# Order of the set-up steps, clearing of the key buffers and number of dummy transposes in the front of a macaron kernel

**Profile.** How to read it: one execution, slowest core, us unless ns; L and a number is a source line. 1 busy time by engine, 2 the same in 40 slices (tenths; PEclk the granted TensorE clock), 3 DMA queues, 4 the chain that set the end, 5 groups by cost and what they waited for, 6 DMA issues and landing times.

```text
span 213.6 us, 7006 instructions; the slowest of 8 cores (210.5 to 213.6 us)
## 1 busy us (share of the span) xinstructions
PE 200.3 (94%) x1813; PEld 168.4 (79%) x1813; DVE 155.7 (73%) x434; ACT 124.2 (58%) x303; POOL 107.7 (50%) x172
## 2 busy tenths in 40 slices
PE   5769999999999999999999999999997999999982
PEld 5669798878889877979689797978876797688762
DVE  3758897789888887858796785666966677666453
ACT  4437866547479764858566555768553565555421
POOL 3652735545727953666645744755264523634400
PEclk9999999999999999999999999999999999999999
DMA  4883000004998978886995968668495967653001
GB/s 119 236 213 90 2 2 3 2 0 98 236 225 189 225 173 194 185 193 166 201 213 127 229 132 197 150 149 193 108 224 123 240 138 159 153 131 77 5 3 48
DMA packets 18722, 29.63 MB, mean 139 GB/s; under 512 B 2666, under 2 KB 14460, under 8 KB 18556
## 3 DMA queue, kind: packets, MB, share of 16 engines
q1 hardware_dynamic: 18536, 29.12, 59.1%
q10 hardware_dynamic: 148, 0.07, 0.1%
HBM read 3.49 MB, written 0.52 MB: 19 GB/s over the span
## 4 chain that ended last, share of the span: by engine, by line
PE 73%; DMA 9%; issue 6%; DVE 5%; SPq 3%; POOL 2%; ACT 1%; DVEq 0%; POOLq 0%; ACTq 0%
PE bank L972 12%; PE bank L931 8%; PE bank L957 7%; PE bank L958 6%; PE bank L1015 6%; DMA qk_parts<-halves_of 5%; PE bank L915 4%; DMA alpha_b<-in_L_ffn_alpha 4%; PE bank L916 3%; PE bank L917 3%; PE bank L990 3%; PE bank L943 2%; PE bank L1033 2%; PE bank L548 2%; PE bank L1034 2%
## 5 line engine op out<-in xcount | busy, mean ns | idle before, releaser
L1227 POOL TENSOR_TENSOR key_sums<-w_raw 128x256 f32<-128x256 f32 x62 | 45.0, 735 | 41.6 <-ACT w_raw L1096 40.7
L1148 DVE TENSOR_REDUCE nm<-bank 128x2 fp32r<-128x512 f32 x64 | 43.9, 686 | 16.6 <-PE bank L931 13.9
L1096 ACT ACTIVATE w_raw<-bank 128x512 f32<-128x512 f32 x64 | 37.0, 594 | 28.0 <-PE bank L958 26.1
L1221 POOL TENSOR_TENSOR halves_of<-k_sum,halves_of 128x256 fp32r<-128x256 f32 x32 | 23.4, 734 | 26.4 <-ACT halves_of L1111 26.3
L957 PE MATMUL bank<-qk_parts 128*128 128x256 f32 x128 | 33.7, 292 | 0.0
L972 PE MATMUL bank<-w_raw,v 128*32 128x256 f32 x512 | 32.4, 381 | 0.2
L958 PE MATMUL bank<-qk_parts 128*128 128x256 f32 x128 | 32.5, 282 | 0.0
L931 PE MATMUL bank<-qk_parts 128*128 128x256 f32 x128 | 28.2, 302 | 2.0 <-DMA qk_parts<-halves_of 1.5
L1104 ACT CAST qk_parts<-bank 1x256 fp32r<-1x256 f32 x64 | 23.2, 362 | 10.0 <-PE bank L943 8.3
L957 PEld LDWEIGHTS bank<-qk_parts 128*128 128x128 f32 x128 | 24.2, 189 | 2.8 <-issue 2.1
L931 PEld LDWEIGHTS bank<-qk_parts 128*128 128x128 f32 x128 | 19.6, 189 | 6.8 <-issue 5.5
(11 more groups left out here) (152 smaller groups left out, 405.5 us busy)
## 6 DMA issues: line engine op xcount, KB each, us to landing
qk_parts<-halves_of SPq DMA_DIRECT2D x64, 256.0 KB, 3.9
qk_parts<-halves_of SPq DMA_DIRECT2D x64, 128.0 KB, 3.7
w_raw<-in_L_attn_W_qkv SPq DMA_DIRECT2D x1, 1536.0 KB, 11.9
wout<-in_L_attn_W_out SPq DMA_DIRECT2D x8, 64.0 KB
out<-x SPq DMA_DIRECT2D x4, 128.0 KB, 2.4
x<-in_x SPq DMA_DIRECT2D x1, 384.0 KB, 5.2
w_raw<-in_L_attn_w_qkv SPq DMA_DIRECT2D x1, 192.0 KB, 4.2
x<-in_x SPq DMA_DIRECT2D x1, 128.0 KB, 2.1
```

Source lines behind the costliest of these rows:

```text
L1096: eng.activation(p1[:, t.exp_at, par, :, :], halves(S_BANK[par], S), ACT.Exp, scale=ATTN1_SCALE).then_inc(q["exp_ready"], 1)
L1148: eng.tensor_reduce(nm1[:, t.slot, :, M_ROW[par]], halves(MAX_BANK, S), AX_X, ALU.max, negate=True).then_inc(q["max_ready"], 1)
L1221: eng.tensor_tensor(k_lo[:, t.at], k_sum[:, t.slot, :], k_hi[:, t.at].bitcast(F32), ALU.subtract).then_inc(q["k_lo_ready"], 1)
L1227: eng.tensor_tensor(key_sums[:, t.n // 2 % 2, 2 * (t.n % 2) + par, :], p1[:, t.exp_at, par, 0, :], p1[:, t.exp_at, par, 1, :], ALU.add).th ...
```

**Old kernel.**

- time, median of 3 runs: 216.39 us (215.56 to 216.76)
- the profiled execution: 215.16 us, span 213.6 us on the slowest core
- spans of the 8 cores: 210.5 to 213.6 us
- TensorE busy: 200.3 us, 94% of the span
- VectorE, ScalarE, GpSimd busy: 155.7, 124.2, 107.7 us
- granted TensorE clock: 0.996 to 1.000 by core
- chain that ended last: TensorE 73%, DMA 9%, issue 6%, VectorE 5%

**Reference program.**

```
x = x + 0.5 * rwkv_ffn(layernorm(x))       # stage A: r = sigmoid(xr W_r^T), k = relu(xk W_k^T)^2, r * (k W_v^T)
x = x + attention0(layernorm(x))           # stage B: one softmax over width 128, w_qkv, w_proj, b_proj
x = x + 0.5 * rwkv_ffn(layernorm(x))       # stage C
x = x + 0.5 * ternary_ffn(layernorm(x))    # stage D: w_ternary from a threshold 0.7 * mean|w|, times alpha
x = x + attention1(layernorm(x))           # stage E, pairs n0..n31: 16 heads of 64, position added to the keys
x = x + 0.5 * ternary_ffn(layernorm(x))    # the last stage, b0..b3
# x: (32, 256, 128) float32
```

**Patch.** On TensorE, `attn0_w` moves from before A0.values to behind A1.turn, `tern_sum` from before A2.turn to behind it, and A1.keys now runs between them. The dummies, two before, become five behind A0.turn, four behind A0.gates and three behind A0.values. ScalarE and VectorE follow with `attn0_w` behind A1.turned, and `tern_abs` behind A0.branch and A2.normalise. The first half of the key buffer is cleared by GpSimd at once behind its constants, ahead of its first deviation; the second half by ScalarE, which writes a constant input scaled by a column of the identity, so that the row of ones comes out with it.

```diff
 pe="""
-    A0.turn warm.2 A0.keys A0.gates setup.attn0_w A0.values A1.turn setup.tern_sum A2.turn A1.keys A2.keys
+    A0.turn warm.5 A0.keys A0.gates warm.4 A0.values warm.3 A1.turn setup.attn0_w A1.keys A2.turn setup.tern_sum
+    A2.keys
     A1.gates A1.values A3.turn A2.gates A2.values B0.turn A3.keys B0.queries setup.tern_turn B0.values B0.scores
 act="""
-    A0.turned A0.relu A0.square A0.gate setup.attn0_w A1.turned A2.turned A1.relu A1.square A2.relu A2.square
+    A0.turned A0.relu A0.square A0.gate A1.turned setup.attn0_w A2.turned A1.relu A1.square A2.relu A2.square
 dve="""
     A0.stats A0.moments A0.normalise setup.first_w A1.stats A1.moments A2.stats A3.stats A2.moments A3.moments
-    A1.normalise setup.tern_abs A0.branch A2.normalise A0.update B0.stats A3.normalise B0.moments setup.tern_w
+    A1.normalise A0.branch A2.normalise setup.tern_abs A0.update B0.stats A3.normalise B0.moments setup.tern_w
 pool="""
-    A0.deviation setup.zeros0 A1.deviation A2.deviation A3.deviation setup.zeros1 B0.deviation B1.deviation
+    A0.deviation A1.deviation A2.deviation A3.deviation B0.deviation B1.deviation
...
 # setup_pool, behind the other constants
             pool.memset(xT[:, :, 0:1], 0.0).then_inc(u["consts_ready"], 1)
-
-        def zeros_pool(par):
-            def run(pool):
-                pool.memset(k_ones[:, par].bitcast(F32), 0.0).then_inc(u["k_zeroed"], 1)
-                pool.wait_ge(u["k_zeroed"], 2 * par + 1)
-                row = M_ROW[par]
-                pool.memset(k_ones[row:row + 1, par].bitcast(F32), 1.0).then_inc(u["k_zeroed"], 1)
-                pool.wait_ge(u["k_zeroed"], 2 * par + 2)
-            return run
+            row = M_ROW[0]
+            pool.memset(k_ones[:, 0].bitcast(F32), 0.0).then_inc(u["k_zeroed"], 1)
+            pool.wait_ge(u["k_zeroed"], 1)
+            pool.memset(k_ones[row:row + 1, 0].bitcast(F32), 1.0).then_inc(u["k_zeroed"], 1)
+            pool.wait_ge(u["k_zeroed"], 2)
...
 # zeros_act
             act.copy(ident_r[:, :], ident[:, :]).then_inc(u["ident_rounded"], 1)
+            row = M_ROW[1]
+            act.activation(k_ones[:, 1].rearrange("p i (h c) -> p i h c", c=P),
+                           ones[:, :].unsqueeze(1).unsqueeze(1).to_broadcast([P, SLOTS, J, P]), ACT.Copy,
+                           scale=ident[:, row:row + 1]).then_inc(u["k_selected"], 1)
...
 # both places that wait for the buffers (TensorE and SyncE)
-                    eng.wait_ge(u["k_zeroed"], 4)
+                    eng.wait_ge(u["k_zeroed"], 2)
+                    eng.wait_ge(u["k_selected"], 1)
```

More of the change, by code:

```diff
@@ L301, in macaron_kernel @@
                           "btern_ready bqkv_T_ready bqk_ready bv_rows_ready bout_ready "
-                          "w1_hi w1_lo attn1_zeroed ident_rounded k_zeroed")
+                          "w1_hi w1_lo attn1_zeroed ident_rounded k_zeroed k_selected")
         xin_v = x_in.rearrange("b (p j) c -> p b (j c)", j=J)
@@ L1280, in macaron_kernel @@
                               **{f"w1_lo{i}": w1_rest(i) for i in range(PIECES)}),
-                     pool=dict(btern=late_setup_pool, zeros0=zeros_pool(0), zeros1=zeros_pool(1),
+                     pool=dict(btern=late_setup_pool,
                                **{f"w1_lo{i}": w1_rest(i) for i in range(PIECES)}))
```

**Forecast.** TensorE was taken as the bound, all but full from about 14 us. Waits of 2.18 us less 1.33 us of dummies and 0.15 us leftover give 0.7 us: 216.39 - 0.7 = 215.7 us, within 214.6 to 216.8 us.

**After the run.** About level: a run takes 0.41% more time than it did.

The changed kernel took 217.11 us (median of 20 runs) beside 216.34 us of the kernel before (20 runs): ratio 1.0041, 95% interval 1.0023 to 1.0059. It is slower by 0.4%, where 0.3% faster was forecast. Ratios and the means over executions leave out those in which the cores of one die ran over 1% longer at a lower clock. The profiled execution took 217.22 us, with spans of 212.9 to 215.7 us on the eight cores and a granted clock of 0.998 to 1.000.

What follows compares the result with a forecast made beforehand.

Steps and rivals of the forecast that it cites:

- The waits at the front of TensorE: TensorE after A0's gates: waits of 1.15, 0.66 and 0.37 us, 2.18 us together, with useful work covering the row-sum wait.
- The head start: First 20 us on TensorE: 2.18 us of waits less 1.33 us of dummies, less 0.15 us, so 0.7 us.
- The waits of 2.18 us: TensorE after A0's gates: projection weight 1.15 us, ternary row sum 0.66 us, normalised block 0.37 us.
- 1.33 us: Cost on TensorE of seven dummies of 0.19 us each put behind A0.gates.
- 0.15 us had been put down: TensorE at the front: estimated leftover wait, taken off the 0.85 us gain.
- The move of the key buffer's clearing: GpSimd and ScalarE early: the 0.95 us clear lay in idle time and both had room, so no gain.
- Most of the head start would last to the end: TensorE busy 9.43 of 10 us from 25 to 35 us, so most of 0.7 us should last.
- The dummies would cost at most their own time: TensorE front: seven dummies cost 1.33 us; three more behind A0.turn fall where it waits for the copy anyway.
- The way to the slower side: Early clears delay A0, VectorE gives back the rest, ten dummies (1.9 us) partly pure cost: 217.6 us; slower 0.15.

**Why the prediction was wrong.**

The main cause of the slowdown of 0.4% is where GpSimd's instructions stand in their list. GpSimd pauses 0.34 us at its 65th or 66th record, whichever instruction that is. The change takes four instructions (two clears, two waits) out of its list ahead of that point, and the pause moves from a bias addition onto the power operation that block C0's normalisation waits for. With four tiny clears of an unused tile put back on GpSimd, and nothing else altered, the changed kernel went from 1.0041 to 0.9976 of the time before, and the span of its cores, on the mean of all executions, from 214.0 to 211.9 us. The clearing of the key buffers by itself, in the old order and with the old dummies, had 213.1 us, the kernel before 211.9 us.

The time of the slowest core shows only part of this. In 38 of 50 executions of the kernel before, one core or more had a granted clock of 0.992 or less and took 214.0 us on the mean, where cores at 0.995 or more took 211.5 us; of the changed kernel these were 2 of 19 executions. So the mean core lost 2.1 us, 1.0%, and the slowest core 0.4%. What makes such cores more frequent in the kernel before stays open.

Point by point:

- The waits at the front of TensorE would be covered. Right: the 1.15, 0.66 and 0.37 us are gone from the timeline.
- The head start would be 0.7 us net of the dummies. The number was met, 0.70 us at the turn of block B2 on the mean of eight cores, but by luck, as three of its terms were off. The waits of 2.18 us were those of the slowest core, and the mean of the eight was 1.75 us. The ten additional dummies cost 0.3 us and not 1.33 us: with two dummies instead of twelve, block B2 turned 19.14 to 19.18 us after block A0 instead of 19.47 to 19.50 us, on the cores that nothing else held up. And 0.50 us of wait came back ahead of the keys of block A2, with up to 0.19 us more ahead of those of A1, where 0.15 us had been put down. Such a mean start also differs from one execution to another: B2 turned at 26.26 us with twelve full dummies and at 26.66 us with twelve tiny ones, both with the four clears.
- The move of the key buffer's clearing would give nothing, as both engines had room. This step failed. The clearing (two instructions of 0.95 us) did lie in idle time, but its instructions also held places in GpSimd's list. Without them the power operation of C0 starts 0.34 us late, now meets VectorE's `w_lo` (0.69 us, started 0.01 us ahead of it), and takes 1.23 us instead of 0.71 us: 0.86 us in all. The bias addition of block B2, now without the pause, starts 0.38 us and not 0.03 us ahead of an earlier `w_lo` of VectorE; that one takes 1.21 us instead of 0.68 us, and TensorE waits 0.37 us for VectorE behind it. This alone is what makes block C0 turn late: with two dummies instead of twelve, one core had the `w_lo` at 0.68 us and turned C0 5.52 us after B2, seven had it at 1.21 us and took 6.38 to 6.39 us, and the power operation was late on all eight. Both effects together, 1.4 us, are by how much later after the turn of B2 the power operation ended (5.78 us with the instructions gone, 4.37 us with four put back). From the turn of B2 to the first projection of attention 1 it took 20.98 us with them gone and 19.65 us with four put back, 1.33 us on the mean of the cores. With the clearing moved alone the earlier `w_lo` kept its 0.68 us, C0 turned no later than before, and the loss up to the first projection was 0.6 us.
- Most of the head start would last to the end because TensorE is nearly full. This step failed as well: the 0.70 us were gone by the turn of block C0, where the changed kernel was 0.17 us behind. Once the places are restored a part does last: with two dummies and four tiny clears, all else as changed, the profiled execution was 1.04 us ahead at block B2 and 0.83 us ahead at the first scores, and the span of its cores on the mean of all executions was 0.4 us shorter than before. The time was 0.9925 (0.9896 to 0.9953) of that before, but most of this goes with the cores of lower granted clock, of which its 12 executions had none: the executions of the kernel before without such a core, 7 of 33, took 214.2 us on the mean beside its 213.9 us. A nearly full TensorE did not show that its queue also stands on single small results of GpSimd and VectorE.
- The dummies would cost at most their own time. This step missed a second loss. Ten more dummies are 20 more records in TensorE's list, and the 16 KB piece of program that is fetched near 53 us comes 2.2 us earlier against the work (4.68 us behind the first projection instead of 6.92 us), into the first transfers of attention 1. These land 3.95 and 4.92 us after their issue instead of 3.21 and 3.91 us, and the first scores wait 0.6 to 1.3 us. With the four tiny clears in place, twelve dummies of 2 x 2 did the same, with landings of 3.91 and 4.91 us and 0.999 of the time before, where two dummies had 0.9925. In the mean span this second loss is smaller than the first: 214.0 us against 213.3 us with two dummies instead of twelve, or 211.9 against 211.5 us with the four clears.
- The way to the slower side was named as a late first deviation of A0, VectorE giving the lead back, and the dummies' 1.9 us. The direction was right and the mechanism was not. The first power operation started at 4.57 us, 0.01 us from before; VectorE gave the lead back only where it waited for GpSimd or overlapped with it; and tiny dummies were no faster than full ones (0.999 and 0.9976 of the time before, both with the four clears).

The lengthening to 1.23 us bears on the Trainium skill, page "SBUF — State Buffer", section "SBUF: two separate sides": GpSimd and VectorE take a shared port pair as an exclusive lock, and whichever starts first holds it for its whole instruction, VectorE operations with two SBUF inputs included where the GpSimd one reads SBUF. This case's traces agree in part. Where the power operation started 0.01 us behind VectorE's two-input `w_lo` it took 1.23 us and ended 0.55 us after `w_lo` did; where the bias addition started 0.38 us ahead of a `w_lo`, the `w_lo` took 1.21 us and ended 0.55 us after the bias addition did. With the clearing moved alone, though, the same two started in the same relation and it was the bias addition that grew, to 1.65 us. And where the power operation started 0.32 us ahead of `w_lo` it took 0.71 us and the `w_lo` its usual 0.69 us, though they overlapped by 0.39 us. A lock held for the whole instruction does not show there, and the measurement decides.

The place-bound pause fits the trace's own queue of program pieces: in the kernel before a piece of 8,192 bytes is fetched at 28.65 us, right behind the pause at 27.99 us, in the changed kernel at 32.46 us, behind the one at 31.55 us; the next pause of the kind stands 127 to 129 records on, at the 193rd or 194th. The Trainium skill, page "Runtime: NRT & Kernel Launch", section "Instruction fetch mechanics", says that each engine's program streams in by blocks and that the cost of crossing one is mostly hidden. That it streams agrees. If the pause is the crossing of such a block, it is not hidden here, with 0.34 us of pause and 0.65% of the kernel's time at stake, and the measurement decides.

What stays open: that fetching itself makes the pause is inferred from the times, since nothing was run with the fetch away; that the two pieces are of GpSimd's and TensorE's program is inferred from what they move with; and that the 16 KB packet is what holds up the transfers is inferred from its start, 1.0 to 2.0 us behind the issue of the first of them in the three kernels with slow landings and 3.2 us or more in the four others, as the profile doesn't say which DMA engine carried it.

**What to carry to other kernels.**

Before a change of some tenths of a per cent is judged, look for unexplained gaps that stand at the same record of an engine's list on all cores, and try the change once more with a few idle instructions added or taken away ahead of them: here the same order of steps was 0.4% slower, or 0.75% faster with four idle clears more and ten dummies fewer. Look at the mean span of all cores beside the time of the slowest: between those two kernels it differs by 2.5 us, and between the kernel before and the faster one by 0.4 us where the time differs by 1.5 us. Instructions that do nothing are not free even in idle time, as they shift what comes later in the list. A sum of waits at the front, taken on all cores and not on the slowest alone, says how large a lead can be, and not that it is kept; follow it from block to block in the timelines.

**What the runs showed that was not expected.**

- GpSimd starts an instruction 0.14 us after its release, but 0.48 us at its 65th or 66th record, on all eight cores of all seven kernels, and again at the 193rd or 194th.
- Two short operations that overlap on GpSimd and VectorE run either without loss to either (0.71 us for the power operation, started 0.32 us ahead of VectorE's `w_lo` of 0.69 us) or with 0.52 us more for the power operation (started 0.01 us behind it).
- One packet of 16 KB, on its way for 1.3 us, goes with 0.7 and 1.0 us more for two transfers of 256 KB that were issued 1.1 us and 0.6 us ahead of it.
- The slowest core's time and the mean core's can move apart: 0.4% and 1.0% here, as single cores of a granted clock of 0.992 or less stand in 38 of 50 executions of the kernel before and in 2 of 19 of the changed one.
